# A graph network on one core: layers 2 and 3's node work in one stage, table zeroing moved, and DVE operands moved to PSUM

**Profile.** The page is one execution under the profiler, slowest core; times in us unless marked ns, Lnnn a source line. Parts: engine busy times, 40 slices in busy tenths (PEclk is TensorE's granted clock), DMA queues, the critical chain, the costliest instruction groups (busy, mean ns, idle before and its releaser), DMA issues. The chain is left out here.

```text
span 7075.6 us, 130400 instructions
## 1 busy us (share of the span) xinstructions
PE 4652.5 (66%) x21390; PEld 4135.5 (58%) x21391; DVE 4207.4 (59%) x12626; ACT 1509.2 (21%) x3781; POOL 4798.9 (68%) x4319
## 2 busy tenths in 40 slices
PE   1577777724554554547777768777777766767675
PEld 1577777624444444437777764367777755666664
DVE  4566666663333333335555555666666667888888
ACT  1100000022222222210000005410000026666664
POOL 0477777648888888877777760057777737777774
PEclk6555555556566666555555559865555558999997
DMA  8344444346666666654444430255655536666775
GB/s 204 90 103 105 105 105 105 80 97 108 109 107 107 109 107 106 107 84 135 136 133 139 137 108 6 92 157 155 157 154 156 156 87 194 196 195 197 201 199 148
DMA packets 773598, 915.30 MB, mean 129 GB/s; under 512 B 120432, under 2 KB 484336, under 8 KB 773408
## 3 DMA queue, kind: packets, MB, share of 16 engines
q1 hardware_dynamic: 482608, 590.99, 27.7%
q0 software_dynamic: 236704, 290.87, 24.2%
q10 hardware_dynamic: 54096, 31.69, 1.9%
HBM read 670.87 MB, written 242.20 MB: 129 GB/s over the span
## 5 line engine op out<-in xcount | busy, mean ns | idle before, releaser
L1359 POOL DMA_INDIRECT t_out<-two_sums,aux x880 | 1374.7, 1562 | 392.0 <-issue 187.8
L697 POOL DMA_INDIRECT aux<-t_rel,aux x831 | 841.6, 1013 | 696.7 <-DVE aux L1213 443.7
L725 POOL DMA_INDIRECT two_sums<-t_gat,two_sums x880 | 872.5, 991 | 470.3 <-DVE two_sums L949 202.4
L1402 PE MATMUL so_pe<-h_norm,aux 128*128 x1760 | 575.9, 430 | 874.1 <-DVE aux L752 874.1
L725 POOL DMA_INDIRECT two_sums<-t_sent,two_sums x880 | 899.8, 1022 | 364.2 <-issue 247.3
L1402 PEld LDWEIGHTS so_pe<-h_norm,aux 128*128 128x128 f32 x1760 | 469.1, 322 | 937.7 <-issue 937.7
L697 POOL DMA_INDIRECT aux<-t_h,aux x831 | 799.9, 963 | 261.6 <-DMA aux<-t_h,aux 138.1
L1188 PE MATMUL in_sum_p<-aux 128*128 x1760 | 688.7, 495 | 285.9 <-POOLq L696 206.2
L1188 PE MATMUL rel_sum_p<-aux 128*128 x1760 | 686.2, 494 | 141.1 <-POOLq L696 112.3
L929 PE MATMUL ge_po<-two_sums,h_norm 128*128 128x136 f32 x1760 | 697.2, 502 | 31.8 <-DVE acc L866 31.6
L1435 DVE SCALAR_TENSOR_TENSOR two_sums<-two_sums,aux 128x128 f32<-128x128 f32 x880 | 239.3, 292 | 763.2 <-DMA t_out<-two_sums,aux 736.6
(11 more groups left out here) (283 smaller groups left out, 9451.5 us busy)
## 6 DMA issues: line engine op xcount, KB each, us to landing
two_sums<-t_relrow SPq DMA_DIRECT2D x440, 256.0 KB
aux<-t_relrow SPq DMA_DIRECT2D x220, 256.0 KB
aux<-t_srcrow SPq DMA_DIRECT2D x220, 256.0 KB
t_sel<-aux SPq DMA_DIRECT2D x220, 256.0 KB
t_selT<-two_sums SPq DMA_DIRECT2D x220, 256.0 KB
two_sums<-t_selT SPq DMA_DIRECT2D x220, 256.0 KB
two_sums<-in_edge_t SPq DMA_DIRECT2D x880, 64.0 KB
two_sums<-t_sel SPq DMA_DIRECT2D x220, 256.0 KB
```

The lines of the kernel that those rows point to most:

```text
L697: nc.gpsimd.indirect_dma_start(rows[:, r % R, :], None, table, bass.IndirectOffsetOnAxis(idx[:, r:r + 1], 0))\
L725: self.nc.gpsimd.indirect_dma_start(rows[:, at.k % R, :], None, table, bass.IndirectOffsetOnAxis(idx[:, at.k:at.k + 1], 0))\
L1359: nc.gpsimd.indirect_dma_start(self.t_out[r % TABLES], bass.IndirectOffsetOnAxis(idx[:, r:r + 1], 0), sums[:, r, :], None, compute_op=ALU. ...
L1402: nc.tensor.matmul(psE[k // B][:, (k % B) * D:(k % B + 1) * D], self.matrix(selT, k), self.hn[:, bass.ds(b, 1), :], start=True, stop=True) ...
```

**Starting point.**

| | before |
|---|---|
| time, median of 3 runs | 7072.77 us (7066.94 to 7075.08) |
| time of the profiled execution | 7077.4 us |
| its span in the profile | 7075.6 us |
| PE busy | 4652.5 us (66%) |
| DVE busy | 4207.4 us (59%) |
| POOL busy | 4798.9 us (68%) |
| ACT busy | 1509.2 us (21%) |
| read from and written to memory | 670.87 MB and 242.20 MB |

**Computes.**

```python
h = jnp.maximum(_layernorm(x), 0.0)
x = x + gat(h)          # layer 1: softmax over the edges of exp(leaky_relu(s_src[src] + s_trg[dst])) * (h @ W_proj)[src]
h = jnp.maximum(_layernorm(x), 0.0)
# layer 2: means over in-edges and out-edges, then a GRU cell
a_in  = seg_mean((h @ W_in.T + b_in)[src], dst)
a_out = seg_mean((h @ W_out.T + b_out)[dst], src)
gi, gh = concat(a_in, a_out) @ w_ih.T + b_ih, h @ w_hh.T + b_hh
r, z = sigmoid(gi_r + gh_r), sigmoid(gi_z + gh_z)
x = x + (1 - z) * tanh(gi_n + r * gh_n) + z * h
h = jnp.maximum(_layernorm(x), 0.0)
# layer 3: mean per relation (7) of h[src], times rel_w, summed; and a root product by the node's type (4)
x = x + einsum('nrc,roc->no', means, rel_w) + (h @ root_w[type].T + root_b[type])
h = jnp.maximum(_layernorm(x), 0.0)
x = x + attention(h, edge_attr)   # layer 4: softmax of mish logits over the edges
```

**Patch.** The zeroing transfers are issued by ACT in `gat_edges`, one per batch of 16 steps. The stores of `h` after layer 1 are awaited by the next `gather_sum` and not at the end of their stage. In both `gather_sum` stages the index row, the index column and the edge weights are kept in a PSUM bank, the turned selection of the relations is made by a comparison of two tensors in place of a comparison with a per-partition scalar, and the product banks are 4 in both (8 before in the one) with 2 for the weights (4 before). In `gat_edges` ACT writes the exponentials a second time, to PSUM, where DVE's scaling reads them; in `att_edges` the attention vector lies in PSUM. `middle` replaces `node_products`, `gru`, `norm` and `relation_nodes`: `W_in` and `W_out` are multiplied into `w_ih` once, the biases enter by one product with a 101-row matrix, the norm's moments come from `bn_stats` by groups of ten blocks, and the relation products of a block follow its GRU by 15 to 20 blocks in one loop. Its relation products have one set of three PSUM banks, two sets before.

```diff
             @block.scalar
             def _(act):
                 act.dma_start(self.x[:], io["x"].rearrange("(b p) d -> p b d", p=P)).then_inc(x_in, 16)
-                act.wait_ge(blanked, 1)
-                for k, a, b in self.pieces_zeroed():
-                    act.dma_start(self.t_out[k].rearrange("(b p) d -> p b d", p=P)[:, a:b, :],
-                                  self.nought[:].rearrange("p (o d) -> p o d", o=1).broadcast_to([P, b - a, 136]))\
-                        .then_inc(self.zeroed, 16)
                 act.wait_ge(x_in, 16)
-    def select_turned(self, dve, at, rows, landed, selT, used, made):
+            if pidx is None:
+                self.nc.vector.tensor_scalar(selT[:, h, :], rows[:, h, :], self.pidx[:, 0:1], None, ALU.is_equal)\
+                    .then_inc(made, B)
+            else:
+                self.nc.vector.tensor_tensor(selT[:, h, :], rows[:, h, :], pidx.broadcast_to([P, B * P]), ALU.is_equal)\
+                    .then_inc(made, B)
+
+    def select(self, dve, at, sel, used, made, iota=None):
 
         if at.k % B == 0:
             hold(dve, used, at.n + B - U)
             self.nc.vector.tensor_tensor(sel[:, at.k // B % G, :].rearrange("p (s n) -> p s n", n=P),
-                                         self.four(self.iota[:]),
+                                         self.four(self.iota[:] if iota is None else iota),
                                          self.spread(self.rel[:, bass.ds(at.n, B)], P), ALU.is_equal)\
                 .then_inc(made, B)
 
...
+                zeroed = []
+
                 def weights(at):
                     if at.k % Q == Q - 1:
                         b = self.batch(at, Q)
+                        if isinstance(b, int) and b < len(self.pieces_zeroed()):
+                            self.zero_piece(act, b)
+                            zeroed.append(b)
                         col = bass.ds(b + 1, 1)
+                        hold(act, q["scaled"], at.n + 1 - Q)
                         hold(act, top["low"], b + 3, go)
                         nc.scalar.activation(cc[:, bass.ds(b, 1)], self.low[:, bass.ds(b, 1)], ACT.Exp,
                                              scale=-1.0, bias=self.low[:, col]).then_inc(q["cc"], 1)
                         nc.scalar.activation(rows[:, at.k - Q + 1:at.k + 1, D:D + H], lg[:], ACT.Exp,
-                                             bias=self.low[:, col]).then_inc(q["exped"], 1)
-                self.steps(act, [(0, weights)], unit=R)
+                                             bias=self.low[:, col])
+                        nc.scalar.activation(psX, lg[:], ACT.Exp, bias=self.low[:, col]).then_inc(q["exped"], 1)
+                act.wait_ge(self.blanked, 1)
+                self.steps(act, [(0, weights)], unit=R, begin=len(self.pieces_zeroed()) * Q // R)
+                for n in range(len(zeroed), len(self.pieces_zeroed())):
+                    self.zero_piece(act, n)
...
                     k = at.k - B + 1
                     hold(dve, q["exped"], self.batch(at, Q) + 1)
                     vals = rows[:, k:k + B, 0:D].rearrange("p s (h f) -> p s h f", h=H)
-                    v.tensor_tensor(vals, vals, rows[:, k:k + B, D:D + H].rearrange("p s (h o) -> p s h o", o=1)
+                    v.tensor_tensor(vals, vals, psX[:, k % Q:k % Q + B, :].rearrange("p s (h o) -> p s h o", o=1)
                                     .broadcast_to([P, B, H, F]), ALU.mult).then_inc(q["scaled"], B)
...
                 table = self.t_h.rearrange("(b p) d -> p b d", p=P)
                 for k, b in enumerate(halves):
                     sp.wait_ge(norm["done"], k + 1)
-                    sp.dma_start(table[:, b, :], self.hn[:, b, :]).then_inc(sent, 16)
-                sp.wait_ge(sent, 32)
+                    sp.dma_start(table[:, b, :], self.hn[:, b, :]).then_inc(self.h_stored, 16)
...
-                w2 = at.take([P, G, B])
-            banks = [self.ps(f"{name}_p{j}", c) for j in range(8)]
-            psO, psW = (banks[0:4], banks[4:8]) if means else (banks, None)
+            psO = [self.ps(f"{name}_po{j}", c) for j in range(4)]
+            psW = [self.ps(f"{name}_pw{j}", c) for j in range(2)]
+            fixed = self.ps(f"{name}_fixed", c)
+            iota, pidx = fixed[:, 0:P], fixed[:, P:P + 1]
+            w2 = fixed[:, P + 8:P + 8 + G * B].rearrange("p (h s) -> p h s", h=G)
             block = c.enter_context(nc.Block())
 
             @block.gpsimd
             def _(pool):
+                if kinds:
+                    pool.wait_ge(self.h_stored, 32)
                 self.gather_tiles(pool, table, rows, R, idx, q["idx"], q["summed"], gathered, q["order"])
...
                     if at.k % B == 0:
                         hold(pe, q["selT"], at.n + B)
-                        hold(pe, q["own"], at.n + B - U)
+                        hold(pe, q["own"], at.n + B - 2 * B)
                     k = at.k
-                    nc.tensor.matmul(psW[k // B][:, (k % B) * 8:(k % B + 1) * 8], self.matrix(selT, k),
+                    nc.tensor.matmul(psW[k // B % 2][:, (k % B) * 8:(k % B + 1) * 8], self.matrix(selT, k),
                                      self.inv[:, bass.ds(b, 1), :], start=True, stop=True).then_inc(q["picked"], 1)
                 if means:
...
                 v.memset(self.acc[:], 0.0).then_inc(q["cleared"], 1)
-                dve.wait_ge(q["cleared"], 1)
+                v.tensor_copy(iota, self.iota[:]).then_inc(q["cleared"], 1)
+                v.tensor_copy(pidx, self.pidx[:, 0:1]).then_inc(q["cleared"], 1)
+                dve.wait_ge(q["cleared"], 3)
 
                 def front(at):
                     self.refill(dve, at, idx, source, q["idx"], q["order"])
                     if at.k % B == 0:
                         hold(dve, stored[at.k // B], at.turn * 16)
-                    self.select(dve, at, sel, q["summed"], q["sel"])
+                    self.select(dve, at, sel, q["summed"], q["sel"], iota)
                     if at.k % B == 0:
                         v.tensor_tensor(hot[:, at.k // B, :].rearrange("p (s n) -> p s n", n=8),
-                                        self.four(self.iota[:, 0:8]),
+                                        self.four(iota[:, 0:8]),
                                         self.spread(self.typ[:, bass.ds(at.n, B)], 8), ALU.is_equal)\
                             .then_inc(q["onehot"], B)
                     if means:
-                        self.select_turned(dve, at, row, landed, selT, q["picked"], q["selT"])
+                        self.select_turned(dve, at, row, landed, selT, q["picked"], q["selT"], pidx)
...
+    def zero_piece(self, act, n):
+
+        k, a, b = self.pieces_zeroed()[n]
+        act.dma_start(self.t_out[k].rearrange("(b p) d -> p b d", p=P)[:, a:b, :],
+                      self.nought[:].rearrange("p (o d) -> p o d", o=1).broadcast_to([P, b - a, 136]))\
+            .then_inc(self.zeroed, 16)
...
-    def gru(self):
+    def middle(self):
...
+        nb, K, W, R, N3 = s.nb, s.node_types, s.node_types * D, s.rels * D, 3 * D
+        half, C, GN = R // 2, 2 * s.nb + 1, 10
+        LAG = GN + 5
...
+            raw = at.take([P, 8 * D])
+            wi, w_in, w_out = raw[:, 0:2 * N3].rearrange("p (k n) -> p k n", k=2), raw[:, 6 * D:7 * D], raw[:, 7 * D:8 * D]
+            joint = at.take([P, 2, N3])
+            wh = at.take([P, N3])
+            w = at.take([P, R + W])
+            rb = at.take([P, W])
+            turned = at.take([P, 2, N3])
+            rows = [raw[:, 0:R], at.take([P, R])]
+            bias = at.take([P, 4 * D])[0:C]
+            spare = Arena(self.wts)
+            gate = spare.take([P, nb, P])
...
+            psT = [self.ps(f"mid_pt{j}", c) for j in range(2)]
+            psG = [self.ps(f"mid_pg{j}", c) for j in range(2)]
+            psR = [self.ps(f"mid_pr{j}", c) for j in range(3)]
+            psH = self.ps("mid_ph", c)
...
+                for n_ in range(nb):
+                    hold(sp, q["rows_kept"], 2 * n_ + 2)
+                    sp.dma_start(table[n_], rows[n_ % 2][:]).then_inc(sent[n_ % 2], 16)
...
+                def turn(i):
+                    hold(pe, q["turned"], i - 1)
+                    for k, a in enumerate((self.acc[:, i, 0:D], self.aux2[:, i, 0:D], h_of(i))):
+                        m = nc.tensor.transpose(psT[i % 2][:, k * D:(k + 1) * D], a, self.ident[:])
+                    m.then_inc(q["turned_ps"], 1)
+
+                def product(i):
+                    hold(pe, q["asked"], i - 1)
+                    hold(pe, q["turned"], i + 1)
+                    o, a = psG[i % 2], turned[:, i % 2, :]
+                    mm(o[:, 0:4 * D], gate[0:C, i, :], bias[:], start=True, stop=False)
+                    mm(o[:, 0:2 * D], a[:, 2 * D:N3], wh[:, 0:2 * D], start=False, stop=False)
+                    mm(o[:, N3:4 * D], a[:, 2 * D:N3], wh[:, 2 * D:N3], start=False, stop=False)
```

(153 more changed lines are left out.)

188 lines of the change are left out of this document (76 added, 112 removed).

**Estimate beforehand.** Bound stage by stage: POOL's issues in the four gathering stages, PE in the node stages of layers 2 and 3. Terms -60 + 10 - 8 - 50 - 85 = -193 gave about 6880 us, 8 in 10 between 6820 and 6970.

**Outcome.** The kernel after takes 6861.55 us, the median of 3 runs (6856.21 to 6861.58), against 7072.77 us. The ratio is 0.97, with a 95% interval of 0.9678 to 0.9722: 211 us less, and faster.

The account below looks back on a forecast made before the run.

Parts of the forecast that it names:

- Start: Before the first barrier: DVE's 59.6 us idle, blamed on a load sharing queues with the zeroing, goes; -60 us.
- Zeroing beside layer 1: The same 28 MB of zeroing run beside layer 1's gathers; charged at only 10 us.
- The ring of 64 gathered tiles: In layer 1's gathers: the ring holds 64 tiles, the reason given for charging the zeroing only 10 us.
- Later wait for the stores of `h`: After layer 1, awaiting the stores of `h` later gives about 8 us.
- Node stages: Layers 2 and 3, PE-paced, about 412 us: joint stage 330 us plus some 30 us setup and drain; -50 us.
- The danger named in the forecast: Joint node stage: single bank set makes PE, ACT and DVE take turns, 10 us a block, +120 us; no separate chance.
- PSUM operands: Gathering stages: PSUM operands shorten POOL's issues; relations 60 us, in-edges 19, layers 1 and 4 perhaps 15 each; 85 counted.

**Why the prediction was right, and which terms of it were not.**

The forecast was 6880 us with a range of 6820 to 6970; 6861.55 us was measured. That the sum came so near is partly luck. The profiled executions differ by 216 us where 193 were forecast, and by their stretches the node stages gave 45 us more than forecast and the start 2 us more, the operands 14 us less, and layer 1 and the stage behind it, with the zeroing and the stores, 11 us less.

The main cause of the 211 us is the joint node stage: with the four old stages alone put back the kernel took 6953.5 us, 92.0 us more. With all operands alone back in SBUF it took 6935.1 us, 73.6 us more; with the zeroing alone back at the start 6900.0 us, 38.5 us more. The three add up to 204 us of the 211, but some 17 us of the operands' share are not part of the gain: with them back in SBUF the in-edges' sum took 1076.6 us, against 1059.3 us in the kernel before.

**Start, forecast at -60 us: right in size, wrong in the reason.** The reason given was that the load that ends the first stage shares the queues with the zeroing. The load of `x` had landed after 16.0 us. The barrier waited for ACT, which spent 109.16 us issuing 16 transfers of 1.7 MB, 6.3 us for one at the median. Beside layer 1 one issue took 0.378 us, and the first gather came 61.8 us earlier.

**Zeroing beside layer 1, charged at 10 us: too low.** Layer 1's edges fell 21.4 us behind within the steps in which the zeroing ran. With the zeroing back at the start and all else as after, layer 1's last scaling came 17.9 us earlier after its first gather. The ring of 64 gathered tiles did not cover it. DVE waits for some 2 us before every eighth add with or without the zeroing; 13 of these waits, each while a zeroing transfer was on its way, took 3.8 to 4.8 us, by estimate 31 us more in all. What DVE waited for in them is not shown; that it is the loads of block numbers into registers, which stand right before, is only argued.

**Later wait for the stores of `h`, forecast at -8 us: right in its own stage, mostly given back.** The stage behind layer 1's sums, from the last sum to the next stage's first instruction on DVE, fell from 84.1 to 75.5 us, but the first scatter then came 16.8 us after that instruction, and 11.4 us after it in the kernel before.

**Node stages, forecast at -50 us: right in kind, mis-sized by half.** They fell by 95 us, from 437.4 to 342.0 us. The forecast set the old stages at 412 us and the new one at 330 us of loop, 6.6 us a block, and 30 us of setup and drain. Measured are 424 us from the old stages' first instruction to the first gather, 312 us of loop and 15 us around it: all three terms were off the same way, by 12, 18 and 15 us. The 6.6 us came from adding durations of products. These are of overlapping instructions: the rows of PE in the joint stage add up to 372 us, though its loop lasts 312 us. A block took 5.6 us where GRU and relations run together. Three of the rows of the kernel after, from 4090 to 4510 us:

```profile
L1592 PE MATMUL mid_pr<-aux,two_sums 128*128 128x448 f32 x200 | 84.5, 545 | 2.3 <-ACT aux L1639 2.3
...
L1576 PE MATMUL mid_pg<-aux,two_sums 101*128 101x512 f32 x100 | 51.3, 594 | 0.4 <-ACT aux L1608 0.4
L1592 PE MATMUL mid_pr<-aux,two_sums 128*128 128x512 f32 x100 | 51.1, 592 | 0.0
```

The Trainium skill's page "Perfetto Trace Analysis" ("Identifying the Most-Contended Engine") warns that the busy share of matmuls is no measure of how near PE is to its limit, because they are pipelined; the 372 us in 312 us agree.

Interleaving gives most of what the new stage gains: with the relation products moved behind the whole GRU, same instructions, the node stages took 403.4 us and the kernel 6915.9 us, 54.4 us more, and PE was busy for 13 of 20 us in the second half. The danger named in the forecast, engines taking turns over the single set of banks, is there where the relations run alone, at 4.1 us a block against 2.9 us in the kernel before; but it is not the banks. With two sets of banks, and the relation products behind the whole GRU, the time was 6918.2 us. The wait is PE's transpose behind ACT's copy, 1.39 us a block, and the GRU's work covers it as long as there is any. How much interleaving would bring against two loops with a better order on ACT was not tried: by 3.1 and 2.9 us a block such loops would take an estimated 300 us, against the 312 us of the interleaved one.

**PSUM operands, forecast at -85 us: near in sum, unevenly spread.** By the stretches of the two profiles they gave 71 us. The mechanism holds: an issue on POOL that starts under a DVE operation with two SBUF operands took 1.16 us, one under the same operation with a PSUM operand 0.95 us. With the operands in SBUF 147 issues of the in-edges' sum started under that operation, at 1173 ns on average; with the index row in PSUM 135 did, at 944 ns, which is also what an issue takes while DVE is idle. The in-edges fell by 17 us of the 19 possible. For the relations the forecast took POOL to stay the pace-setter; its issue did fall from 1013 to 944 ns, 57 us in all, but the stretch fell by 35 us, since DVE became the limit: its turned selection went from 0.48 to 0.68 us for four tiles, and its last sum came 28.9 us after POOL had begun the last gather, where it was 5.4 us in the kernel before. With that one operation alone changed back the kernel took 6842.8 us, 18.8 us less than the kernel after, while the issue rose only to 952 ns. Layer 4 gave 19 us, about the 15 forecast, and lost 11 us with the operands back in SBUF. Layer 1 gave none that can be seen beside the zeroing: with all operands back in SBUF, its stretch from first gather to first scatter was 1269.2 us against 1272.6 us, though its gathers were issued over 1144.8 us and not 1129.8 us. With the zeroing at the start, and so out of DVE's way, layer 1's last scaling came 1155.9 us after the first gather, 6.4 us sooner than in the kernel before.

**What to carry to other kernels.**

Read the pace of two loops from windows in which the engine is full, not from summed durations; a loop that idles between its products can hide under one that doesn't, and the order of an engine's copies can make that idling where banks seem to. Before a wait is called new, look at the same place in the other run, where the profile may put it down to another engine. Before moving a transfer, look at how long its issue holds the engine that a barrier waits for, and count what its bytes disturb where they go. Moving an operand of DVE to PSUM frees POOL's issues, but where it makes the DVE operation slower it pays only as long as POOL and not DVE sets the pace.

**What the hardware showed that was not expected.**

The granted TensorE clock differed between runs over the same instructions, and the work did not. Windows from 180 to 1200 us, of the kernel after and then of the run with the relation products after the whole GRU, which is the same kernel up to there:

```profile
180.00:1200.00 1020.00, 747.23 (x3174) 704.36 (x3174) 610.00 (x1787) 39.69 (x141) 778.05 (x795) 0.50 0.53 133
```

```profile
180.00:1200.00 1020.00, 747.28 (x3174) 704.33 (x3174) 610.28 (x1789) 39.66 (x141) 778.05 (x795) 1.00 0.52 133
```

One ran at a granted clock of 0.50 (1.2 GHz) and one at 1.00 (2.4 GHz), with the same 3174 products in the same window. POOL's 880 gathers took 1130.7 and 1131.3 us. So in this stretch, where PE was busy for 747 of 1020 us, a row's granted clock alone says nothing of the time.

An issue of a transfer of 1.7 MB held ACT for 6.3 us where 16 follow one another, and for 0.378 us where they are some 20 us apart.
